# Loads of the first expert, biases and attention weights taken in another order and on other engines in a macaron transformer block

### What is the reference?

```python
def _L0_ffn_ref(x, Wg, Wu, Wd):           # 8 experts, hidden 128, ffn 512, summed
    def expert_step(acc, w):
        wg, wu, wd = w
        return acc + (silu(x @ wg) * (x @ wu)) @ wd, None
    ...
def _L0_attn_ref(X, Wq, bq, Wk, bk, Wv, bv, Wo, bo, gamma, beta, lam):   # 16 heads, D = 64
    Q = einsum('bse,hec->bhsc', X, Wq) + bq      # c = 2 D: Q1, Q2
    K = einsum('bse,hec->bhsc', X, Wk) + bk
    V = einsum('bse,hed->bhsd', X, Wv) + bv
    A1 = einsum(Q1, K1) / sqrt(D); A2 = einsum(Q2, K2) / sqrt(D)
    P = softmax(A1) - lam * softmax(A2)
    Y = concat(P @ V) @ Wo + bo
    return ((Y - mean) * rsqrt(var + eps) * gamma + beta) * (1.0 - 0.8)
x = L0_attn_X
x = x + 0.5 * _L0_ffn_ref(_layernorm(x), Wg, Wu, Wd)
x = x + _L0_attn_ref(_layernorm(x), ...)
x = x + 0.5 * _L0_ffn_ref(_layernorm(x), Wg, Wu, Wd)
```

### What was edited?

The first expert's three loads get a semaphore each, and its first matrix is issued between the halves of x; its low part of the up matrix is made by GpSimd instead of VectorE, and one of VectorE's normalizations comes behind its first weight split. The biases bq, bk, bv and bo are loaded as rows, turned by one TensorE transpose at step 12 and copied by VectorE at step 14. The attention weights come as 12 transfers with a semaphore each, two behind each expert from 2 on, and ScalarE casts them. The scale of the scores no longer goes on Wq but on the input of the q projection, which GpSimd makes (z8_hi, z8_lo) at the start of the attention, and k of head 1 is projected ahead of q of head 0.

```diff
...
     wo_hi, wo_lo = m.sb("wo_hi", [P, PAIRS, E], F32R), m.sb("wo_lo", [P, PAIRS, E], F32R)
-    raw_bq, bq_s, bk_s, bo_s = m.sb("raw_bq", [P, H]), m.sb("bq_s", [P, H]), m.sb("bk_s", [P, H]), m.sb("bo_s", [P, 1])
-    raw_bv, bv_s = m.sb("raw_bv", [P, PAIRS]), m.sb("bv_s", [P, PAIRS])
+    bq_s, bk_s, bo_s = m.sb("bq_s", [P, H]), m.sb("bk_s", [P, H]), m.sb("bo_s", [P, 1])
+    bv_s = m.sb("bv_s", [P, PAIRS])
+    BIAS_ROWS = 2 * H + PAIRS + 1
+    bias_rows = m.sb("bias_rows", [BIAS_ROWS, P])
+    z8_hi, z8_lo = m.sb("z8_hi", [P, S], F32R), m.sb("z8_lo", [P, S], F32R)
     raw_lam, minus_lam, one_minus_lam = m.sb("raw_lam", [P, 1]), m.sb("minus_lam", [P, 1]), m.sb("one_minus_lam", [P, 1])
...
     A_STEP = {FC * (2 + n // 2) + 1 + n % 2: piece for n, piece in enumerate(A_PIECES)}
-    A_LOADS = 4
-    BIASES = 7
+    a_in = [m.sem(f"a_in{n}") for n in range(len(A_PIECES))]
+    ROW_LOADS, BIASES = 4, 3
+    TURN_ROWS, TAKE_ROWS = 12, 14
     def piece_of(piece):
...
+    def loads(u):
+        return 3 * DMA * (u // RING + u % RING)
     def lo_count(u):
...
-    FIRST = [("k", 0), ("q", 0), ("k", 1), ("q", 1)]
+    FIRST = [("k", 0), ("k", 1), ("q", 0), ("q", 1)]
     FIRST_BANK = [psT[:].rearrange("p k q -> p (k q)"), psA[1][:, 0], psO[:], psM[:]]
...
         def load_use(u):
...
             if u == RING:
-                sp.wait_ge(w_first, 3)
+                sp.wait_ge(w_first, 2)
+                sp.wait_ge(w_first_pool, 1)
             elif u > RING:
...
-        def load_attention():
-            sp.dma_start(raw_qk[:, :, 0:P], Wq.rearrange("h e c -> e h c")).then_inc(in_weights, DMA)
-            sp.dma_start(raw_qk[:, :, P:2 * P], Wk.rearrange("h e c -> e h c")).then_inc(in_weights, DMA)
-            sp.dma_start(raw_v, Wv.rearrange("h e d -> e h d")).then_inc(in_weights, DMA)
-            sp.dma_start(raw_o, Wo.rearrange("(g p) e -> p g e", p=P)).then_inc(in_weights, DMA)
+        def load_piece(n):
+            kind, first, end = A_PIECES[n]
+            at = slice(first, end)
+            if kind == "v":
+                sp.dma_start(raw_v[:, at], Wv[at].rearrange("h e d -> e h d")).then_inc(a_in[n], DMA)
+            elif kind == "o":
+                sp.dma_start(raw_o[:, at], Wo.rearrange("(g p) e -> p g e", p=P)[:, at]).then_inc(a_in[n], DMA)
+            elif kind == "q":
+                sp.dma_start(raw_qk[:, at, 0:P], Wq[at].rearrange("h e c -> e h c")).then_inc(a_in[n], DMA)
+            else:
+                sp.dma_start(raw_qk[:, at, P:2 * P], Wk[at].rearrange("h e c -> e h c")).then_inc(a_in[n], DMA)
+        def load_rows():
+            sp.dma_start(bias_rows[0:H], bq).then_inc(in_rows, DMA)
+            sp.dma_start(bias_rows[H:2 * H], bk).then_inc(in_rows, DMA)
+            sp.dma_start(bias_rows[2 * H:2 * H + PAIRS], bv.rearrange("(g n) d -> g (n d)", n=2)).then_inc(in_rows, DMA)
+            sp.dma_start(bias_rows[2 * H + PAIRS:BIAS_ROWS], bo.rearrange("(a e) -> a e", a=1)).then_inc(in_rows, DMA)
         def load_biases():
-            with nc.allow_non_contiguous_dma("biases by channel, once"):
-                sp.dma_start(raw_bq[:], bq.rearrange("h c -> c h")).then_inc(in_bias, DMA)
-                sp.dma_start(bk_s[:], bk.rearrange("h c -> c h")).then_inc(in_bias, DMA)
-                sp.dma_start(raw_bv[:], bv.rearrange("(g n) d -> (n d) g", n=2)).then_inc(in_bias, DMA)
-                sp.dma_start(bo_s[:], bo.rearrange("(e a) -> e a", a=1)).then_inc(in_bias, DMA)
-            sp.dma_start(gamma_b[:, 0], gamma.rearrange("(a e) -> a e", a=1).to_broadcast([P, E])).then_inc(in_bias, DMA)
-            sp.dma_start(beta_b[:, 0], beta.rearrange("(a e) -> a e", a=1).to_broadcast([P, E])).then_inc(in_bias, DMA)
-            sp.dma_start(raw_lam[:], lam.rearrange("(a b) -> a b", a=1).to_broadcast([P, 1])).then_inc(in_bias, DMA)
-        for half in range(HALVES):
+            with nc.allow_non_contiguous_dma("one value for all partitions, once"):
+                sp.dma_start(gamma_b[:, 0], gamma.rearrange("(a e) -> a e", a=1).to_broadcast([P, E])).then_inc(in_bias, DMA)
+                sp.dma_start(beta_b[:, 0], beta.rearrange("(a e) -> a e", a=1).to_broadcast([P, E])).then_inc(in_bias, DMA)
+                sp.dma_start(raw_lam[:], lam.rearrange("(a b) -> a b", a=1).to_broadcast([P, 1])).then_inc(in_bias, DMA)
+        def load_x(half):
             sp.dma_start(x_a[:, tiles[half]], X_v[:, tiles[half]]).then_inc(x_in[half], DMA)
-        load_use(0)
+        load_x(0)
+        sp.dma_start(raw[0][:, 0], Wg[0]).then_inc(first_in[0], DMA)
+        load_x(1)
+        sp.dma_start(raw[1][:, 0], Wu[0]).then_inc(first_in[1], DMA)
+        sp.dma_start(raw[2][:, 0].rearrange("p (c n) -> p c n", c=FC), Wd[0].rearrange("(c p) n -> p c n", p=P)).then_inc(first_in[2], DMA)
         load_use(1)
-        load_biases()
-        load_use(2)
-        load_use(3)
-        load_attention()
-        for u in range(4, NE + RING):
+        load_rows()
+        for u in range(2, NE + RING):
             load_use(u)
+            for n in (2 * u - 4, 2 * u - 3):
+                if n < len(A_PIECES):
+                    load_piece(n)
+            if u == 3:
+                load_biases()
         for u in range(NE + RING, PASSES * NE):
...
             norm_scale(norm)
+        pool.wait_ge(w_hi_done, 2)
+        nc.gpsimd.tensor_tensor(w_lo[1][:, 0], raw[1][:, 0], f32(w_hi[1][:, 0]), ALU.subtract).then_inc(w_first_pool, 1)
         for k in range(3):
...
             norm_scale(norm)
+        pool.wait_ge(z_hi_done, 2 * HALVES)
+        nc.gpsimd.tensor_scalar(z8_hi[:], f32(z_hi[:]), SCORE_SCALE, 1.0, ALU.mult, ALU.mult).then_inc(z8_done, 1)
+        pool.wait_ge(z_lo_done, 2 * HALVES)
+        nc.gpsimd.tensor_scalar(z8_lo[:], f32(z_lo[:]), SCORE_SCALE, 1.0, ALU.mult, ALU.mult).then_inc(z8_done, 1)
         for i in range(SLOTS + MIX):
...
         def small_biases():
             dve.wait_ge(in_bias, BIASES * DMA)
-            nc.vector.tensor_scalar(bq_s[:], raw_bq[:], SCORE_SCALE, None, ALU.mult).then_inc(bias_done, 1)
             nc.vector.tensor_scalar(minus_lam[:], raw_lam[:], -1.0, None, ALU.mult).then_inc(bias_done, 1)
...
             nc.vector.tensor_scalar(one_minus_lam[:], raw_lam[:], -1.0, 1.0, ALU.mult, ALU.add).then_inc(bias_done, 1)
-            dve.wait_ge(bias_done, 4)
-            nc.vector.tensor_scalar(bv_s[:], raw_bv[:], one_minus_lam[:], None, ALU.mult).then_inc(bias_done, 1)
-        def high_attention(piece):
-            source, hi, _lo = piece_of(piece)
-            dve.wait_ge(in_weights, A_LOADS * DMA)
-            if piece[0] == "q":
-                nc.vector.tensor_scalar(source, source, SCORE_SCALE, None, ALU.mult).then_inc(q_scaled, 1)
-                dve.wait_ge(q_scaled, piece[1] // 4 + 1)
-            nc.vector.tensor_copy(hi, source).then_inc(a_hi_done, 1)
+            dve.wait_ge(rows_turned, 1)
+            nc.vector.tensor_scalar(bq_s[:], psT[:, 0, 0:H], SCORE_SCALE, None, ALU.mult).then_inc(bias_done, 1)
+            nc.vector.tensor_copy(bk_s[:], psT[:, 0, H:2 * H]).then_inc(bias_done, 1)
+            nc.vector.tensor_copy(bo_s[:], psT[:, 0, 2 * H + PAIRS:BIAS_ROWS]).then_inc(bias_done, 1)
+            dve.wait_ge(bias_done, 6)
+            nc.vector.tensor_scalar(bv_s[:], psT[:, 0, 2 * H:2 * H + PAIRS], one_minus_lam[:], None, ALU.mult).then_inc(bias_done, 1)
         def hidden(g):
...
                     low_h(NC * f + c - 1)
-                if f == 0 and c in A_STEP:
-                    high_attention(A_STEP[c])
-                if f == 0 and c == 4:
+                if f == 0 and c == TAKE_ROWS:
                     small_biases()
...
                     k = LATE_STEP[i]
-                    dve.wait_ge(loaded[LATE_U % RING], 3 * DMA * (LATE_U // RING + 1))
+                    dve.wait_ge(loaded[LATE_U % RING], loads(LATE_U))
                     nc.vector.tensor_copy(w_hi[k][:, LATE_U % RING], raw[k][:, LATE_U % RING]).then_inc(w_hi_dve, 1)
...
-        first_norms(0, x_a)
+        for half in range(HALVES):
+            norm_stats(("z", 0, half), lambda j: x_a[:, j])
+        norm_z(("z", 0, 0), lambda j: x_a[:, j])
         low_first(0)
+        norm_z(("z", 0, 1), lambda j: x_a[:, j])
         low_z(0, 0)
         low_z(0, 1)
-        low_first(1)
         low_first(2)
...
     def _(act):
         def split_high(u, k):
-            act.wait_ge(loaded[u % RING], 3 * DMA * (u // RING + 1))
+            if u == 0:
+                act.wait_ge(first_in[k], DMA)
+            else:
+                act.wait_ge(loaded[u % RING], loads(u))
             wait(act, (g_done, u_done, d_done)[k], FC * (u - RING + 1))
             nc.scalar.activation(w_hi[k][:, u % RING], raw[k][:, u % RING], ACT.Copy).then_inc(w_hi_done, 1)
+        def high_attention(n):
+            source, hi, _lo = piece_of(A_PIECES[n])
+            act.wait_ge(a_in[n], DMA)
+            nc.scalar.activation(hi, source, ACT.Copy).then_inc(a_hi_done, 1)
         def high_z(n, half):
...
```

(33 more changed lines are left out.)

### What did one profiled run look like?

How to read it: one execution, slowest core, us unless ns; L and a number is a source line. 1 busy time by engine, 2 the same in 40 slices (tenths; PEclk the granted TensorE clock), 3 DMA queues, 4 the chain that set the end, 5 groups by cost and what they waited for, 6 DMA issues and landing times.

```text
span 354.6 us, 5184 instructions; the slowest of 8 cores (348.8 to 354.6 us)
## 1 busy us (share of the span) xinstructions
PE 326.9 (92%) x1642; PEld 218.6 (62%) x1642; DVE 273.1 (77%) x506; ACT 253.5 (71%) x554; POOL 226.6 (64%) x207
## 2 busy tenths in 40 slices
PE   6695889999697989999999999999989899999996
PEld 5574667667394555455555555555546788888884
DVE  3454399999858998789998888889796875666563
ACT  1635566666247989889999999999974267777762
POOL 2403488888613989879999989887991305545510
PEclk9698999999979999999999999999999999999999
DMA  5579842322300000000011000000000000333100
GB/s 157 54 75 299 215 138 89 91 85 89 92 2 1 2 2 0 2 1 0 2 31 58 3 0 2 1 3 0 0 2 0 3 1 5 107 113 104 30 0 31
DMA packets 23563, 16.74 MB, mean 47 GB/s; under 512 B 8432, under 2 KB 18416, under 8 KB 23536
## 3 DMA queue, kind: packets, MB, share of 16 engines
q1 hardware_dynamic: 23536, 16.41, 18.3%
HBM read 16.14 MB, written 0.26 MB: 46 GB/s over the span
## 4 chain that ended last, share of the span: by engine, by line
PE 54%; DVE 19%; SPq 9%; POOL 6%; ACT 5%; issue 3%; DMA 2%; DVEq 0%; ACTq 0%; POOLq 0%
PE psA L830 9%; PE psT L847 5%; PE psA L35 5%; PE psO L856 5%; PE psA L36 5%; PE psA L39 5%; DVE neg_max L520 3%; PE psY L35 3%; PE psY L39 3%; PE psY L36 3%; POOL e L404 3%; DVE e L484 3%; DMA room<-in_L_attn_Wo_dram 2%; PE psM L35 2%; POOL e L398 2%
## 5 line engine op out<-in xcount | busy, mean ns | idle before, releaser
L520 DVE TENSOR_REDUCE neg_max<-psA 128x1 f32<-128x512 f32 x128 | 82.0, 682 | 11.4 <-PE psA L830 10.9
L691 ACT ACTIVATE e<-psA,neg_max 128x512 f32<-128x512 f32 x128 | 87.3, 696 | 3.5 <-DVE neg_max L520 3.1
L484 DVE TENSOR_TENSOR e<-psA,e 128x512 f32<-128x512 f32 x64 | 44.1, 689 | 34.0 <-ACT e L654 22.6
L404 POOL TENSOR_TENSOR e<-e 128x512 f32<-128x512 f32 x48 | 63.2, 1317 | 5.6
L398 POOL TENSOR_SCALAR e<-e,recips 128x512 f32<-128x512 f32 x48 | 42.6, 888 | 20.1 <-DVE recips L524 20.0
L654 ACT ACTIVATE e<-psA 128x512 f32<-128x512 f32 x64 | 38.0, 594 | 24.1 <-PE psA L39 23.2
L378 POOL TENSOR_TENSOR wg_lo<-raw_g,wg_hi 128x512 fp32r<-128x512 f32 x15 | 23.6, 1574 | 32.1 <-ACT wg_hi L645 32.1
L698 ACT ACTIVATE room<-psT 128x512 f32<-128x512 f32 x60 | 36.6, 610 | 8.9 <-PE psT L847 8.5
L847 PE MATMUL psT<-ident,e 128*128 128x128 f32 x240 | 39.3, 286 | 0.1
L847 PEld LDWEIGHTS psT<-ident,e 128*128 128x128 f32 x240 | 25.2, 141 | 21.8 <-issue 20.1
L378 POOL TENSOR_TENSOR wd_lo<-raw_d,wd_hi 128x512 fp32r<-128x512 f32 x15 | 20.6, 1373 | 23.7 <-ACT wd_hi L645 23.7
(11 more groups left out here) (162 smaller groups left out, 741.0 us busy)
## 6 DMA issues: line engine op xcount, KB each, us to landing
raw_g<-in_L_ffn_Wg_dram SPq DMA_DIRECT2D x16, 256.0 KB, 2.7
raw_u<-in_L_ffn_Wu_dram SPq DMA_DIRECT2D x16, 256.0 KB, 3.0
raw_d<-in_L_ffn_Wd_dram SPq DMA_DIRECT2D x16, 256.0 KB, 3.8
room<-in_L_attn_Wv_dram SPq DMA_DIRECT2D x1, 512.0 KB, 10.6
room<-in_L_attn_Wo_dram SPq DMA_DIRECT2D x1, 512.0 KB, 8.8
x_a<-in_L_attn_X_dram SPq DMA_DIRECT2D x2, 128.0 KB, 2.7
out_dram<-x_b SPq DMA_DIRECT2D x2, 128.0 KB, 1.8
gamma_b<-in_L_attn_gamma_dram SPq DMA_DIRECT2D x1, 64.0 KB, 7.3
```

The costliest lines, as they stand in the source:

```text
L404: nc.gpsimd.tensor_tensor(e1[:, i % E1], e1[:, i % E1], e2[:, i % E2], ALU.add).then_inc(probs_pool, 1)
L484: nc.vector.tensor_tensor(hid[:, g % 2], psU[g % 2], gate[:, g % 2], ALU.mult).then_inc(hid_done, 1)
L520: nc.vector.tensor_reduce(neg_max[:, i % E1, n:n + 1], psA[i % 2][:, n], axis=AX_X, op=ALU.max, negate=True).then_inc(max_done, 1)
L691: nc.scalar.activation(e, psA[i % 2][:, n], ACT.Exp, bias=neg_max[:, i % E1, n:n + 1], accum_out=sums[:, i % E1, n:n + 1]).then_inc(exp_do ...
```

### How long did it take before?

| what | value |
| --- | --- |
| time, median of 3 runs | 354.52 us (353.56 to 354.62) |
| profiled execution | 356.66 us, span 354.6 us |
| spans of the 8 cores | 348.8 to 354.6 us |
| busy share of PE, DVE, ACT, POOL | 92%, 77%, 71%, 64% |
| DMA packets under 512 B | 8432 of 23563 |
| attention loads Wq, Wk, Wv, Wo, issue to landing | 10.2, 11.6, 10.6, 8.8 us |
| GpSimd scale of 128x512 (L398) | 888 ns mean |

### What happened to the run time?

Change in run time: -4.3%.

The changed kernel takes 339.66 us in its profiled execution, against a median of 354.52 before: the ratio is 0.9574 (95% interval 0.9534 to 0.9613), which is 15.1 us less. The median of its four runs is 346.33 us, since in two of them the cores of one die ran at a granted clock of 0.915; those two are left out of the ratio. The spans of the eight cores are now 335.4 to 337.7 us (before: 348.8 to 354.6). The traced execution before took 356.66 us, 2.1 more than the median, so the slowest cores of the two traces lie 16.9 us apart and not 15.1; the means of the eight spans, 351.7 and 336.6, lie 15.1 apart.

A forecast was written before the change was run, and what follows sets the result against it. The prediction took stalls and cold clock in the first feed-forward, some 19.5 us, as what the change could act on. Its terms summed as 354.5 - 14 - 2 + 1 = 339.5 us, range 336 to 345.

The forecast's parts named there:

- the first feed-forward 14 us shorter: First feed-forward: with its stalls removed it takes 69 to 75 us, likeliest 72, instead of 86.0: minus 14 us.
- the first matmul 2 us sooner: Start: with a semaphore for each first-expert matrix the first matmul comes 2 to 3 us sooner, counted as minus 2.
- the attention's start 1 us later: Start of the attention: q's input is scaled on GpSimd, 0.89 us per tensor; the first score comes about 1 us later.
- The way to a slower kernel: First feed-forward: ScalarE waits for each of twelve pieces ahead of the next gate; 375 us, chance of slower 0.02.
- The stops of the stage: First feed-forward: ScalarE waits 7.2 us for expert 2's weights, VectorE 4.6 for attention loads, TensorE 7.2 for VectorE's products.
- The attention and the second feed-forward keep their lengths: After the attention's start: attention and second feed-forward take as long as before, adding nothing to the sum.

### Why the time came out as predicted, and where the steps missed

The main cause of the 15.1 us gained: in the first feed-forward, TensorE stood behind three things in turn, and the change takes all three away, so that the stage runs almost without a stop, 69.6 us instead of 86.0 on the slowest core, with 66.7 for the same matmuls in the second feed-forward. The three are the load queue and the DMA engines held by biases loaded by channel, one semaphore over 3 MB of attention weights, and casts on a VectorE that shares its time with GpSimd. None of them is the cause by itself. Put back alone in the changed kernel they cost 6.2, 10 and 5.5 us, 21.7 together, more than the whole gain. Done alone in the kernel before, the bias rows gave nothing (ratio 0.9998) and the twelve loads, each with its own semaphore, 3.6 us (0.9899): with the rows alone VectorE's wait for the attention weights grew from 4.6 to 10.5 us, and expert 4 opened at 53.4 us as before. Rows and twelve loads together, with the casts still on VectorE, gave 9.4 us (345.14, one run that had also the new order of the start), more than 0 + 3.6. The casts on ScalarE, with the score scale moved off Wq, gave the last 5.5. How much of the 9.4 is the new order of the start is not shown.

The prediction was 339.5 us from three terms: the first feed-forward 14 us shorter, the first matmul 2 us sooner, the attention's start 1 us later. The total met the measured time (339.66), in part by luck. As means over the eight cores of the two traces the three terms measured 14.5 shorter, 1.0 sooner and 0.2 later, and 0.2 us more came behind the first score: 15.1 us. So the large term was nearly right, and the two small ones fell short on opposite sides, so that their misses nearly cancelled. Between the slowest cores of the two traces they measured 16.4 shorter, 0.1 later and 0.6 sooner, 16.9 us in all; the traced execution before, 356.66 us, was itself 2.1 us over the median.

- *The first feed-forward shrinks from 86 to 72 us, because its stalls and not TensorE set its length.* The mechanism was right, the size on the slowest core somewhat small: 69.6 us, 16.4 instead of 14. The prediction allowed 5.5 us over the unhindered 66.5 for the low clock at the start and for twelve casts and subtractions beside the matmuls; it took 2.6 to 3. Counted from the same gate matmul, 1.3 of them lie in the first expert, in whose first 3 us the granted clock was 0.51 (at 1.00 from 14.6 us on), 0.4 in the expert in which TensorE turns the bias rows, and 0.9 at the end: VectorE's last subtraction took 1.37 us there beside one of GpSimd's (0.69 in the second feed-forward), and TensorE waited 0.6 us for it. The way to a slower kernel, ScalarE waiting for each attention piece, did not open. The pieces landed in a median of 5.4 to 6.4 us after their issue, the first two in 8.2 and 8.5, but each was issued some 15 us or more ahead of its cast (the first at 13.5 us, its cast at 31.4), and no engine waited for one.
- *The stops of the stage are ScalarE's wait for expert 2's weights (7.2 us), VectorE's for the last attention load (4.6) and TensorE's for VectorE's products (7.2).* The causes were the right three, but these figures are not what they are worth; the 14 us came from the length of the second feed-forward and did not rest on them. The last one was misread: it is the wait of TensorE's weight loads (PEld), which overlap its matmuls. The matmuls themselves (PE) waited 3.2 us for those products, and once 4.1 us for a gate that stood behind expert 2's weights:

```profile
PE psA L35 <- ACT e L654: 4.1, 1, 4.1
...
PE psA L35 <- DVE e L484: 3.2, 4, 2.0
```

  In all TensorE was idle for 10.4 us of the stage before and for 0.6 after. The other 6 us or so went with matmuls that were in flight longer, in part at the lower clock: the granted clock was 0.65 in the first 8.3 us of the stage before, 0.90 in the next 14 and 0.98 behind. The profile shows, too, only what is left of a wait after those ahead of it: the one for the attention weights read 4.6 us, and four loads under one semaphore cost 10 when put back alone.
- *The first matmul comes 2 to 3 us sooner.* This step failed. As a mean over the cores it came 1.0 us sooner (10.13 instead of 11.16), and on the slowest core at 11.62 us instead of 11.53. The chain of waits of the changed kernel shows why:

```profile
1.63 4.74 DMA x_a<-in_L_attn_X_dram
6.40 0.50 DVE bn L471 x2
...
8.48 1.22 DVE z L483
9.74 0.73 PE psO L803 x2
10.47 1.49 PE psT L794 x7
11.96 0.43 PE psA L35
```

  The second half of x lands behind the 256 KB that now go ahead of it (6.40 us; before VectorE could take it at 4.24), VectorE's second normalization now stands behind a weight's low part and lasts 1.54 us instead of 0.60, beside GpSimd's new subtraction of the up matrix (8.14 to 9.61 us), and seven idle turns of TensorE, at a granted clock of 0.50, end after the input is ready. Moving x alone did not help: with both halves of x loaded ahead of the first matrix the kernel took the same 339.1 us, and on its slowest core the second normalization still began at 8.02 us and lasted 1.54. A sooner first matmul did not pay in full either. On a core of the changed kernel whose first matmul came at 8.17 us TensorE then stood 2.01 us, as ScalarE casts expert 1, which lands at 11.10 us, ahead of the first gate:

```profile
11.10 0.63 ACT L675 ACTIVATE wg_hi<-raw_g 128x512 fp32r<-128x512 f32 x1 [1.43 <-DMA raw_d<-in_L_ffn_Wd_dram]
...
12.67 1.07 ACT L689 ACTIVATE e<-psA 128x512 f32<-128x512 f32 x2
...
13.30 0.50 PE L35 MATMUL psA<-z_hi,wg_hi 128*128 128x512 f32 x1 [2.01 <-ACT e L689]
```

- *The attention begins 1 us later, for the scaled input of q.* The sign was right for the projections, the size a little large: from the first projection to the first score it is 0.7 us more (3.32 to 4.00, alike on all cores); a scaling on GpSimd took 0.62 us, not 0.89. What the prediction left out is the stretch ahead of it, from the end of the feed-forward to the first projection, which on the slowest core fell from 6.61 to 5.35 us, and as a mean over the cores from 5.86 to 5.35. On that slowest core the granted clock of this stretch was 0.65 before, for a good part at the lower of the two levels (1.2 and 2.4 GHz), and its 22 idle turns took 4.43 us; in the changed kernel the clock was 1.00 there on every core, and they took 2.56. TensorE had been busy for 9.35 of the 13 us up to the end of the feed-forward before, and for 11.94 after. But on another core of the kernel before it had also been busy for 9.35 of 13 us, and the clock was 1.00 and the stretch 5.36 us, so what let the clock fall there stays open. The windows view of that stretch, before and after (columns: stretch, length, busy time and instructions of PE, PEld, DVE, ACT, POOL, clock, DMA share, GB/s):

```profile
98.50:104.60 6.10, 6.10 (x39) 6.10 (x39) 4.07 (x18) 2.00 (x4) 1.45 (x2) 0.65 0.01 3
```

```profile
82.10:86.90 4.80, 4.59 (x37) 3.87 (x36) 3.83 (x17) 2.02 (x4) 1.44 (x2) 1.00 0.31 86
```

  On the slowest cores that is a net 0.6 us gained; as a mean over the cores 0.2 us were lost, where 1 was forecast.
- *The attention and the second feed-forward keep their lengths.* Right: 246.7 us from the first score to the end of the span on the slowest core, before and after.

### What carries over to other kernels?

A wait in a profile is what the waits ahead of it have left over. Where several stand in series in front of one engine, measure one by undoing it in the kernel that has them all removed; done alone in the old kernel it may show nothing, as loading the biases as rows did (ratio 0.9998), and still be worth 6 us. Read a kernel's stages on all its cores: here the slowest core alone shows 16.9 us of gain and their mean the 15.1 that the times show. Give each transfer that a pipeline takes piece by piece its own semaphore, and keep small scattered transfers out of a queue that the next weights go through. When the unhindered twin of a stage is in the same trace, its length is a good base for a forecast of the stage once its stops are gone: 66.5 us there, 69.6 here.

### What did the runs show of the hardware?

- Loading 8 KB of bias by channel held the issue queue for 4.15 us and landed 8.0 us after its issue; the same 8 KB as 16 rows took 0.42 us to issue, and a 256 KB weight lands in a median of 2.9 to 4.2 us. The small transfers also held up what came behind them: with the columns put back, the 256 KB issued right behind the biases landed after 10.5 us instead of 5.8, and from 10 to 16 us the DMA engines were busy 42% of the time for 12 GB/s. The Trainium skill, "DMA: Bandwidth & Descriptors", section "Specifications", puts the smallest transfer that runs at line rate at 512 B; the packets under 512 B fell from 8432 to 3289 with the change, and the low rate beside the columns agrees in direction, but no run here tells where the limit lies.
- Four loads of 512 KB or more behind one another hold the queue too: 17 us for 3 MB (18.9 to 35.9 us) even with no bias columns ahead of them; the 16 DMA engines were busy 63% on average in those 17 us, and 97% from 29 to 42 us.
- A VectorE cast of 128x512 took 0.41 us, and 1.52 when it started while a GpSimd subtraction was under way; the same cast on ScalarE took 0.62 us beside one. GpSimd's own subtraction took 1.3 us with VectorE idle for most of it (at 12.01 us of the changed kernel), and up to 1.75 with VectorE's subtractions beside it.
- A granted clock of 1.00 instead of 0.65 in the 6 us behind the first feed-forward went with 1.3 us less on the slowest core (5.35 instead of 6.61 us); over the eight cores, one of which had 1.00 already before, it was 0.5 us.
